# First column tile of the probabilities split in halves, and the last rows of x copied into PSUM

**Trace summary.** One profiled execution on the slowest core, in us unless ns is written; L12 is line 12 of the kernel. 1 busy time (PEld: TensorE's weight loads), 2 busy tenths in 40 slices (PEclk: granted clock), 3 DMA queues, 4 the chain that ended last, 5 costly groups with the idle time before them and its releaser, 6 DMA issues.

```text
span 149.4 us, 2180 instructions; the slowest of 8 cores (147.7 to 149.4 us)
## 1 busy us (share of the span) xinstructions
PE 142.5 (95%) x640; PEld 117.5 (79%) x640; DVE 98.0 (66%) x163; ACT 65.1 (44%) x109; POOL 13.9 (9%) x38
## 2 busy tenths in 40 slices
PE   6999999999999999999999999999999999999960
PEld 6988888887788888688888888878888888888840
DVE  0466478679999996794856947988337427538422
ACT  3344693679966535037153372893320220221001
POOL 2000000000000000000000000000041441340621
PEclk9999888899999999999999999999999999999996
DMA  2999993000000440049670440000002433221021
GB/s 78 230 259 173 293 237 141 2 0 0 0 0 4 114 167 0 2 140 245 196 247 19 140 140 7 0 0 0 0 0 72 140 75 102 109 70 70 32 111 72
DMA packets 6636, 13.77 MB, mean 92 GB/s; under 512 B 736, under 2 KB 1248, under 8 KB 6624
## 3 DMA queue, kind: packets, MB, share of 16 engines
q1 hardware_dynamic: 6480, 13.50, 31.7%
q10 hardware_dynamic: 144, 0.13, 0.3%
HBM read 11.53 MB, written 2.10 MB: 91 GB/s over the span
## 4 chain that ended last, share of the span: by engine, by line
PE 93%; DVE 2%; issue 2%; ACT 1%; POOL 0%; DVEq 0%; ACTq 0%; POOLq 0%
PE ps L331 27%; PE ps L333 27%; PE ps L332 27%; PE ps L347 4%; PE ps L354 2%; PE ps L381 2%; PE ps L357 2%; DVE b_lo L869 1%; PE ps L395 1%; PE ps L388 1%; PE ps L400 1%; DVE stats L931 0%; DVE probs L877 0%; DVE xt_raw L1068 0%; ACT b_hi L593 0%
## 5 line engine op out<-in xcount | busy, mean ns | idle before, releaser
L331 PE MATMUL ps<-b_hi 128*128 128x512 f32 x64 | 25.0, 391 | 0.0
L333 PE MATMUL ps<-b_hi,b_lo 128*128 128x512 f32 x64 | 24.9, 389 | 0.0
L332 PE MATMUL ps<-b_lo,b_hi 128*128 128x512 f32 x64 | 24.9, 389 | 0.0
L897 DVE TENSOR_TENSOR b_lo<-probs,b_hi 128x1024 fp32r<-128x1024 f32 x8 | 9.8, 1224 | 13.6 <-ACT b_hi L655 13.6
L655 ACT CAST b_hi<-probs 128x1024 fp32r<-128x1024 f32 x8 | 8.4, 1050 | 21.0 <-PE ps L333 20.9
L331 PEld LDWEIGHTS ps<-b_hi 128*128 128x128 f32 x64 | 12.0, 188 | 2.8 <-issue 0.3
L333 PEld LDWEIGHTS ps<-b_hi,b_lo 128*128 128x128 f32 x64 | 12.0, 188 | 2.6
L332 PEld LDWEIGHTS ps<-b_lo,b_hi 128*128 128x128 f32 x64 | 12.0, 188 | 2.4
L331 PE MATMUL ps<-w_hi,xt_hi 128*128 128x512 f32 x32 | 13.0, 406 | 0.0
L333 PE MATMUL ps<-w_hi,xt_lo 128*128 128x512 f32 x32 | 13.0, 406 | 0.0
L332 PE MATMUL ps<-w_lo,xt_hi 128*128 128x512 f32 x32 | 13.0, 406 | 0.0
(11 more groups left out here) (125 smaller groups left out, 276.7 us busy)
## 6 DMA issues: line engine op xcount, KB each, us to landing
xt_raw<-adj_t SPq DMA_DIRECT2D x8, 512.0 KB, 3.7
xt_raw<-x_t SPq DMA_DIRECT2D x8, 256.0 KB, 11.7
xt_raw<-x SPq DMA_DIRECT2D x8, 256.0 KB, 3.7
out<-xt_raw SPq DMA_DIRECT2D x8, 256.0 KB, 2.0
probs<-wk_t SPq DMA_DIRECT2D x4, 256.0 KB, 5.4
probs<-w SPq DMA_DIRECT2D x4, 256.0 KB, 10.8
probs<-wq_t SPq DMA_DIRECT2D x2, 256.0 KB, 6.9
probs<-wq_t SPq DMA_DIRECT2D x3, 128.0 KB, 5.4
```

The source lines that it names most:

```text
L331: pe.matmul(dst, left[0], right[0], start=first, stop=False, skip_group_check=onto)
L332: pe.matmul(dst, left[0], right[1], start=False, stop=False, skip_group_check=onto)
L333: return pe.matmul(dst, left[1], right[0], start=False, stop=last, skip_group_check=onto)
L897: nc.vector.tensor_tensor(p_lo[:, n % 2, :, :], probs[:, :, tile(n)], p_hi[:, n % 2, :, :].bitcast(F32), ALU.subtract).then_inc(p_split, 1)
```

**Timings so far.**

| what | before |
|---|---|
| time, median of 3 runs | 149.66 us (149.54 to 150.91) |
| the profiled execution: its own time, span of its slowest core | 150.95 us, 149.4 us |
| spans of the 8 cores | 147.7 to 149.4 us |
| mean granted TensorE clock of the cores | 0.972 to 0.988 |
| PE busy | 142.5 us, 95% of the span |
| DVE, ACT, POOL busy | 98.0, 65.1, 13.9 us |
| granted clock in 40 slices of 3.7 us, in tenths | 8 in slices 5 to 8 (15 to 30 us), 9 in the others but the last, which has 6 |
| one step of the chain at 18.55 us and at 81.19 us (one matmul of the three passes each) | 0.26 us, 0.23 us |

**Task.**

```python
def _L0_gnn_ref(feature, graph, weight, wq, wk):
    output = jnp.einsum('bni,io->bno', feature, weight)
    q = jnp.einsum('bni,io->bno', feature, wq)
    k = jnp.einsum('bni,io->bno', feature, wk)
    alpha = jnp.einsum('bno,bmo->bnm', q, k)
    alpha = jnp.maximum(alpha, 0.0) * (graph != 0).astype(alpha.dtype)
    alpha = jax.nn.softmax(alpha, axis=1)
    return jnp.einsum('bnm,bmo->bno', alpha, output)
x = _layernorm(x + _L0_gnn_ref(x, adj, L0_gnn_weight, L0_gnn_wq, L0_gnn_wk), axis=-1)
```

**Modification.** The first column tile of the probabilities (n = 0) is split in two halves of four row blocks: ScalarE copies the upper half's hi part ahead of the last exponential, VectorE takes both halves with one `split_v` between them, and TensorE waits for the lower half only at the fifth row block. For the last tile (n = 7) ScalarE copies the rows of x straight into the PSUM bank, and all the products of that tile accumulate onto it; the identity matrix, its two products and the split of those rows go. T4's product waits for the two splits of x one by one. In group 0, `form_c22` comes ahead of the first mask on VectorE, and ScalarE's first split of T4 comes ahead of `store_e`.

```diff
                     pe.wait_ge(a_split, a_split_count(r))
                 hi, lo = a_operand(r)
                 for k in range(KH):
+                    if c == 0 and r == T4:
+
+                        pe.wait_ge(xt_split, KT + k + 1)
                     if c == 0 and r in (T1, T2, T3, R22):
                         pe.wait_ge(s_split, {T1: 0, T2: 1, T3: 2, R22: 3}[r] * KH + k + 1)
                     mm = passes(dst[c], (hi[:, k, tile(c)], lo[:, k, tile(c)]), x_block(r, k),
...
             for c in range(KH):
                 pe.wait_ge(q_p5_added, c + 1)
                 q_product(q22_ps, T2, c, True, q_p6_done)
-            pe.wait_ge(xt_split, KT + KH)
             for c in range(KH):
                 q_product(q_t3_ps, T4, c, True, q_t3_done)
             for c in range(KH):
...
             for n in range(MT):
-                pe.wait_ge(p_split, n + 1)
+                if n == 0:
+                    pe.wait_ge(first_upper_split, 1)
+                else:
+                    pe.wait_ge(p_split, n + 1)
                 if n >= MIX:
                     pe.wait_ge(summed, n - MIX + 1)
                 if n == MT - 1:
-                    pe.wait_ge(identity_made, 1)
-                    pe.wait_ge(x_hi_done, 1)
-                    pe.matmul(mix_ps[n], identity[:, :], x_hi, start=True, stop=False)
-                    pe.wait_ge(x_split, 1)
-                    pe.matmul(mix_ps[n], identity[:, :], x_lo, start=False, stop=False)
+                    pe.wait_ge(last_rows_placed, 1)
                 for m in range(MT):
                     if n == 0:
                         pe.wait_ge(v_split, m + 1)
+                    if n == 0 and m == PAIRS:
+                        pe.wait_ge(p_split, 1)
                     mm = passes(mix_ps[n], (p_hi[:, n % 2, m, :], p_lo[:, n % 2, m, :]),
-                                (v_hi[:, m, :], v_lo[:, m, :]), m == 0 and n < MT - 1, m == MT - 1)
+                                (v_hi[:, m, :], v_lo[:, m, :]), m == 0 and n < MT - 1, m == MT - 1,
+                                n == MT - 1)
                 mm.then_inc(mixed, 1)
         @block.scalar
...
                     act.wait_ge(mixed, n - 1)
                 nc.scalar.copy(p_hi[:, n % 2, :, :], probs[:, :, tile(n)]).then_inc(p_hi_done, 1)
+
+            def split_first_p(rows_of, done):
+                nc.scalar.copy(p_hi[:, 0, rows_of, :], probs[:, rows_of, tile(0)]).then_inc(done, 1)
             act.dma_start(wqk_raw[:, 0, 0:D // 2], wq_t[tile(0), 0:D // 2]).then_inc(wq0_loaded[0], DMA)
...
             store_v(4)
             copy_p1(0)
             store_p5(0)
+            split_b(T4, 0)
             store_e(0)
-            split_b(T4, 0)
             split_b(T4, 1)
             for i in range(1, PAIRS):
                 copy_p1(i)
...
             for m in range(PAIRS - 1):
                 split_v(m)
             softmax(MT - 2)
+
+            act.wait_ge(exp_done, MT - 1)
+            split_first_p(slice(0, PAIRS), first_upper_hi_done)
             softmax(MT - 1)
             act.wait_ge(exp_done, MT)
-            split_p(0)
+            split_first_p(slice(PAIRS, MT), p_hi_done)
             for m in range(PAIRS - 1, MT):
                 split_v(m)
             for n in range(1, MT):
-                if n == 3:
-                    act.wait_ge(diagonal_cut, 1)
-                    nc.scalar.copy(identity[:, :], diagonal[:, :]).then_inc(identity_made, 1)
+                split_p(n)
                 if n == MT - 1:
-                    act.wait_ge(v_done, MT)
+                    act.wait_ge(summed, n - MIX + 1)
                     act.wait_ge(rows_loaded[n % XS], DMA * (MT // XS))
-                    nc.scalar.copy(x_hi, rows[:, n % XS, :]).then_inc(x_hi_done, 1)
-                split_p(n)
+                    nc.scalar.copy(mix_ps[n], rows[:, n % XS, :]).then_inc(last_rows_placed, 1)
             n = MT - 1
             act.wait_ge(last_centred, 1)
...
                 dve.wait_ge(p_hi_done, n + 1)
                 nc.vector.tensor_tensor(p_lo[:, n % 2, :, :], probs[:, :, tile(n)],
                                         p_hi[:, n % 2, :, :].bitcast(F32), ALU.subtract).then_inc(p_split, 1)
+
+            def split_first_p(rows_of, hi_done, done):
+
+                dve.wait_ge(hi_done, 1)
+                nc.vector.tensor_tensor(p_lo[:, 0, rows_of, :], probs[:, rows_of, tile(0)],
+                                        p_hi[:, 0, rows_of, :].bitcast(F32), ALU.subtract).then_inc(done, 1)
             def mask(m, cols, scores, done):
...
                     clip(2 * i - 1, lower_masked)
                     invert(2 * i - 2)
+                if i == 0:
+
+                    form_c22(i)
                 dve.wait_ge(c11_done, i + 1)
                 dve.wait_ge(graph_loaded[0], DMA * (i + 1))
                 mask(upper, half(0), group_ps[i][0], c11_masked)
-                form_c22(i)
+                if i > 0:
+                    form_c22(i)
                 form_c12(i)
                 dve.wait_ge(c12_done, i + 1)
...
                 split_v(m)
             invert(MT - 2)
             invert(MT - 1)
-            split_p(0)
-            for m in range(PAIRS - 1, MT):
+            split_first_p(slice(0, PAIRS), first_upper_hi_done, first_upper_split)
+            split_v(PAIRS - 1)
+            split_first_p(slice(PAIRS, MT), p_hi_done, p_split)
+            for m in range(PAIRS, MT):
                 split_v(m)
             split_p(1)
             for n in range(MT):
-                if n + 2 == MT - 1:
-                    dve.wait_ge(x_hi_done, 1)
-                    nc.vector.tensor_tensor(x_lo, rows[:, (MT - 1) % XS, :], x_hi.bitcast(F32),
-                                            ALU.subtract).then_inc(x_split, 1)
                 if n + 2 < MT:
                     split_p(n + 2)
                 finish(n)
```

More of the change, by code:

```diff
@@ L100, in graph_attention_layernorm @@
         primer = sb("primer", [P, 1], F32)
-        diagonal = sb("diagonal", [P, P], F32)
-        identity = sb("identity", [P, P], F32R)
         ps = ctx.enter_context(nc.psum_tensor("ps", [P, 8, BANK], F32))
@@ L181, in graph_attention_layernorm @@
         p_split = sem("p_split")
[L182 to L186, removed]
+        first_upper_hi_done = sem("first_upper_hi_done")
+        first_upper_split = sem("first_upper_split")
+        last_rows_placed = sem("last_rows_placed")
         mixed = sem("mixed")
@@ L199, in graph_attention_layernorm @@
         right_normed = sem("right_normed")
-        x_hi, x_lo = xt_hi[:, 0, 0:D], xt_lo[:, 0, 0:D]
         def half(h):
@@ L1085, in _ @@
             nc.gpsimd.memset(minus_half[:, :], -0.5).then_inc(constants, 1)
[L1086 to L1089, removed]
             pool.wait_ge(constants, 2)
```

**Estimate beforehand.** The prediction took TensorE to bound the kernel wherever the change touches it. Its terms, 0.29 + 0.53 + 0.08 + 0.46 = 1.36 us saved, gave 148.3 us, with a range from 147.8 to 149.3 us.

**After the run.** Change in run time: -1.0%.

The changed kernel takes 148.18 us (median of 6 runs, 147.86 to 148.49), the kernel before 149.68 us beside it. The ratio is 0.9896 with a 95% interval of 0.9866 to 0.9925, so the change saves 1.50 us, 1.0%. Runs in which some cores showed a lower granted clock all through are left out of every time here.

What follows compares the result with a forecast made beforehand.

Steps and rivals of the forecast that it cites:

- TensorE bounds the kernel at every place that the change touches: TensorE, busy for 95% of the span, sets the time there; only a pause or matmul taken from its stream shortens it.
- T4's product: 0.29 us: At the start of T4's product, separate waits remove 0.21 us of pause and 0.08 us of slow restart.
- T4 of group 0: 0.53 us: In group 0, T4 waits for VectorE's sum; the sum ahead of the mask saves 0.45 us plus 0.08 us slow restart.
- close finish: In group 0, the sum should end just in time for T4, about 0.1 us to spare; part may stay.
- The start of the last stage: at least 0.08 us: The last stage's first matmul loses its slow restart, at least 0.08 us; the upper half is ready about a microsecond earlier.
- The identity products: 0.46 us: In tile 7, two products of one step each go, 0.46 us; ScalarE's copy replaces them during tile 6.
- The sum of 1.36 us: Total saving on TensorE's stream: 0.29 + 0.53 + 0.08 + 0.46 us, which gives 148.3 us.
- the 1% that the prediction held likelier not to be passed: Whole kernel: gain near 1%; chances faster by over 1% 0.38, within 1% 0.58, slower by over 1% 0.04.
- A lower granted clock as the way to the other side: On TensorE, 15 us at steps of 0.26 instead of 0.23 us costs about 1.7 us, giving 150.0 us; no separate chance.

**Why the prediction of 148.3 us came close, point by point.**

The measured 148.18 us lies 0.1 us from the predicted time. The main cause of the gain is that TensorE's stream, which bounds the kernel there, has become 1.51 us shorter between T2's product, the last one ahead of the change, and the last matmul (107.62 us before, 106.11 us after, median of the 8 cores), and the time fell by 1.50 us with it. Putting parts of the change back showed what each took from this stretch: the identity products 0.49 us, the orders of VectorE and ScalarE in group 0 0.52 us, the single wait of T4's product together with the whole first tile 0.47 us. With the identity products and the orders of group 0 both back, the kernel took 148.63 us where the changed kernel took 147.55 us on the same chip, 1.08 us for the two. That the forecast was met to 0.1 us is in part luck: on that chip the change saved 1.8 us (149.37 us before), with the same 106.11 us in the stream.

- **TensorE bounds the kernel at every place that the change touches.** This held for the whole change (1.51 us in the stream, 1.50 us in the time) and for the two parts put back together (1.08 us in both), and the 5.5 us from the start of the last matmul to the end did not change. One part alone is shown by the traces only: the three kernels with a part back took 148.10 to 148.28 us, no clear difference from 148.18 us.
- **T4's product: 0.29 us, by a wait for each split of x in place of one for both.** It measured 0.29 us between the traces, 0.22 us of pause and 0.07 us of slow restart (the first matmul behind a pause took 0.47 us, not 0.39 us, and delayed the next). In the run that put the single wait back, 0.21 and 0.08 us returned.
- **T4 of group 0: 0.53 us, because the sum on VectorE is put ahead of the mask.** The size held (0.48 us in the trace after, 0.52 us when both orders were undone), but the reason named was not needed. With the mask ahead of the sum again and ScalarE's earlier split kept, the stream did not lengthen (106.10 us). Before the change the splits of T4, then the mask and then the sum followed each other on VectorE, and the sum came late. Once ScalarE hands VectorE the first block of T4 ahead of `store_e`, the mask fits into the 0.90 us in which VectorE otherwise waits for T3's product. Whether the order on VectorE would be enough without the earlier split was not tried, so its share stays open; an estimate from the trace with both orders back says that it would. The forecast of a close finish was right: T4's first weight load began 0.11 us ahead of its matmul, where 0.22 us is usual, and the matmul came in step.
- **The start of the last stage: at least 0.08 us.** This term was mis-sized. The prediction counted only the slow restart of the first matmul; the stretch became 0.19 us shorter, because the pause ahead of it (0.32 us between starts instead of 0.23 us) went as well.
- **The identity products: 0.46 us, two steps.** They measured 0.49 us when put back and 0.53 us between the two traces. ScalarE's copy of the rows of x into the PSUM bank, which replaces them, ended 3.7 us ahead of its use and cost TensorE nothing. The Trainium skill, in "PSUM — Partial Sum Buffer", section "The four PSUM rules", says that a matmul that does not open a group adds to what ScalarE wrote where the bank's elements are marked as written, as they are after any matmul has written them, and overwrites it where the mark was cleared. By that rule this copy could stand in because tile 3's matmuls had written the same bank. The trace does not show the marks; it shows all 24 products of tile 7 at steps of 0.23 us with no product of TensorE ahead of them that places x.
- **The sum of 1.36 us** came out 0.15 us short of the 1.51 us, mostly in the last stage: 0.11 us at its start and 0.07 us at the identity products, while T4 of group 0 gave 0.05 us less than forecast. The time lay just beyond the 1% that the prediction held likelier not to be passed (ratio 0.9896, 0.9866 to 0.9925).
- **A lower granted clock as the way to the other side** did not show. All six runs of the changed kernel had a mean of 0.989 or more on every core, and so had ten later runs of the kernel before, at 149.5 us; so the clock explains neither the gain nor a loss.

The slow restart goes with late weight loads. With the mask ahead of the sum and `store_e` ahead of T4's split again, the load for T4's first matmul begins 0.03 us ahead of it and the matmul takes 0.47 us; in step, a load begins 0.22 us ahead, a full step, and a matmul takes 0.39 us. The Trainium skill, in "TensorE: Matmul & The Clock Gate", section "Step-by-step: what each phase is for", says that weights of the next tile load while the present one is multiplied; the trace agrees, with 0.19 us of load inside each 0.23 us step. A wait takes that overlap away once for each pause, which fits the 0.08 us; no run separates the late load from the wait itself.

**What to carry to other kernels.**

In a stream that is bound by one engine throughout, look for pauses of a few tenths of a microsecond by the distance between neighbouring starts, and count the slow first instruction behind each pause as well as the pause. A small change is told in the trace by the distance between two marks on the bounding engine, on all cores. The time of the slowest of eight cores can hide a part of 0.5 us when the two kernels are not timed side by side: with one part put back the kernels took 148.10 to 148.28 us, no clear difference from the 148.18 us of an earlier set of runs, while two kernels on one chip differed by the 1.08 us that their streams differed by. Where two edits act on one wait, undo each alone before giving either the credit; one of the two that turns out to be enough does not show the other to be useless.

**What was not expected of the hardware.**

The slowest core in the profiled execution of the kernel before had a granted clock of 0.82 between 15 and 30 us, with matmul steps of 0.26 us instead of 0.23 us, and a span of 149.4 us; in ten later executions every core had a mean of 0.989 or more, with a median core span of 147.3 us. TensorE had been busy without a break in that stretch. Cores 4 to 7 were back at 1.00 from about 25 us on, the others from 30 us on; what brought it about no run shows. So two single profiles differed by 3.1 us for a change worth 1.5 us.

One spread between cores comes from the stretch ahead of the change. In the profiled execution of the changed kernel with both orders of group 0 put back, seven cores had spans of 145.7 to 146.6 us and one 147.9 us. From T2's product to the last matmul all eight took 106.59 to 106.67 us, but T2's product began at 35.69 us on the late core and at 33.59 to 34.50 us on the others. The waits of that core (us in total, times, longest) show where it fell behind:

```profile
PE ps L324 <- DVE w_lo L773: 2.0, 1, 2.0
PE ps L340 <- POOL filler_bits L1086: 1.5, 1, 1.5
PE ps L324 <- DVE probs L877: 0.3, 1, 0.3
```

TensorE waited 2.0 us once for a split of the weights, up to 19.12 us, where the changed kernel's slowest core waited 0.3 us for it. One late core sets the time, which is that of the slowest: that execution took 149.44 us, the median of the kernel is 148.27 us.
